# A scan kernel's preparing chain moved a step apart, its first layer's state and y copies moved to ScalarE and TensorE, and a sixth diagonal set of its second layer moved to GpSimd

## The diff under test

In the first layer ScalarE copies the carried states, TensorE adds the image's earlier y into PSUM by a product with the identity (two matmuls of 128 x 512 a step), and ScalarE writes the sum back. In the second layer VectorE's addition of y moves one scan earlier, and GpSimd makes six of the 16 diagonal sets, ScalarE ten, instead of five and eleven. In both layers the preparing chain's parts are moved to other units: each part stands a unit behind the one that it needs, the turning of B now follows the first half of the softplus, and its second half is done in the next step.

```diff
@@ -282,7 +282,7 @@
...
-            return n % 2 == 1 if p == 0 else ly == 1 and n in (0, 7, 9, 11, 13)
+            return n % 2 == 1 if p == 0 else ly == 1 and n in (0, 1, 9, 13, 14, 15)
@@ -321,17 +321,16 @@
...
             def turn_b(s, st):
                 e = s.e
-                e.wait_ge(cr_done, st.p + 1)
+                e.wait_ge(ar_done, 2 * st.p + 1)
                 for j in range(4):
-                    m = e.matmul(ps[:, M0 + 1, NS * j:NS * j + NS], cr[0:32, j * P:j * P + P], ident[0:32, NS:2 * NS],
+                    m = e.matmul(ps[:, M0, NS * j:NS * j + NS], cr[0:32, j * P:j * P + P], ident[0:32, NS:2 * NS],
                                  start=True, stop=True)
                 m.then_inc(bt_ps, 1)
             def dt(s, ly, st):
                 e, w = s.e, lay[ly]
+                e.wait_ge(cr_done, st.p + 1)
                 for h in range(2):
-                    if h == 1:
-                        e.wait_ge(bt_done, st.p + 1)
                     e.matmul(by_block(ps[:, M0 + h, :]), w["wdt"][32:XR, st.kw, h * P:h * P + P], cr[32:XR, :],
                              start=True, stop=True).then_inc(dt_done, 1)
@@ -368,10 +367,18 @@
...
-            def skipped(s, ly, st):
+            def kept(s, st):
                 e, k, c = s.e, st.k, st.c
-                if ly == 1 and k < 2:
+                for h in range(2):
+                    y = ps[:, Y0 + h, :]
+                    y = turned(y) if st.back else y
+                    e.matmul(y.rearrange("p (a b) -> p a b", a=ROWS), ident[:, :], image(k, c)[:, h], start=False, stop=False)
+
+            def skipped(s, st):
+
+                e, k, c = s.e, st.k, st.c
+                if k < 2:
                     for h in range(2):
                         y = ps[:, Y0 + h, :]
                         v = order(1, k, c, h)
@@ -385,7 +392,10 @@
...
-                    s.skipped(ly, st)
+                    if ly == 0:
+                        s.kept(st)
+                    else:
+                        s.skipped(st)
                 e.wait_ge(g_done, i + 1)
                 for u in range(2):
@@ -395,28 +405,28 @@
...
                 s.xproj(ly, its[0], 0)
+                s.dt(ly, its[0])
                 s.turn_b(its[0])
-                s.dt(ly, its[0])
                 s.turn_du(its[0], 1)
                 s.inputs(ly, its[0], 0)
                 if its[1].opens:
                     s.xproj(ly, its[1], 1)
-                    s.turn_b(its[1])
                     s.dt(ly, its[1])
                 for st in its:
                     nx = its[st.it + 1] if st.it + 1 < ITS else None
-                    prep = coming(its, st, 2)
+                    prep, late = coming(its, st, 2), coming(its, st, 1)
                     for n in range(NS):
                         if n + 1 < NS:
                             s.inputs(ly, st, n + 1)
                         elif nx:
                             s.inputs(ly, nx, 0)
-                        if nx and n == 9:
+                        if late and n == 0:
+                            s.turn_b(late)
+                        if nx and n == 10:
                             s.turn_du(nx, nx.p + 1)
-                        if prep and n == 11:
+                        if prep and n == 12:
                             s.xproj(ly, prep, st.it + 2)
-                        if prep and n == 12:
-                            s.turn_b(prep)
+                        if prep and n == 14:
                             s.dt(ly, prep)
                         if n >= 2:
                             s.ysum(ly, st, n - 2)
@@ -471,6 +480,7 @@
...
                 e.activation(ps[:, M0:M0 + 2, :], tmp[:, :, :], ACT.Ln, bias=1.0)
@@ -486,6 +496,23 @@
...
                              ACT.Copy).then_inc(dut_done, 1)
+
+            def keep_y(s, st):
+
+                e = s.e
+                e.wait_ge(ysum_done, NS * (st.it + 1))
+                y = ps[:, Y0:Y0 + 2, :]
+                y = turned(y) if st.back else y
+                e.activation(image(st.k, st.c), y.rearrange("p s (a b) -> p s a b", a=ROWS), ACT.Copy).then_inc(evac, 1)
+
+            def keep_state(s, st, n):
+
+                e, i = s.e, st.it * NS + n
+                if st.last:
+                    return
+                e.wait_ge(scan_done, 2 * i + 2)
+                x = 2 * (i % NHS)
+                e.activation(carry[:, st.k, 2 * n:2 * n + 2], H[:, x:x + 2, T - 1], ACT.Copy).then_inc(carried, 1)
             def decays(s, ly, st, n):
                 e, w, it = s.e, lay[ly], st.it
@@ -518,35 +546,41 @@
...
                     s.copy_rows(its[1])
-                    s.copy_b(its[1])
-                    s.abs_relu(ly, its[1])
-                    s.exp(its[1])
-                    s.log(its[1])
-                    s.square(its[1], 1)
+                    s.abs_relu(ly, its[1], 0)
                 for st in its:
                     nx = its[st.it + 1] if st.it + 1 < ITS else None
-                    prep = coming(its, st, 2)
+                    prep, late = coming(its, st, 2), coming(its, st, 1)
                     for n in range(NS):
                         if n + 2 < NS:
                             s.decays(ly, st, n + 2)
                         elif nx:
                             s.decays(ly, nx, n + 2 - NS)
-                        if nx and n == 9:
+                        if ly == 0 and n:
+                            s.keep_state(st, n - 1)
+                        elif ly == 0 and st.it:
+                            s.keep_state(its[st.it - 1], NS - 1)
+                        if late and n == 0:
+                            s.abs_relu(ly, late, 1)
+                        if late and n == 1:
+                            s.copy_b(late)
+                            s.exp(late)
+                        if late and n == 2:
+                            s.log(late)
+                        if late and n == 3:
+                            s.square(late, st.it + 1)
+                        if ly == 0 and st.it and n == 2:
+                            s.keep_y(its[st.it - 1])
+                        if nx and n == 11:
                             s.copy_du(nx)
-                        if prep and n == 11:
+                        if prep and n == 13:
                             s.copy_rows(prep)
-                        if prep and n == 12:
-                            s.copy_b(prep)
-                        if prep and n == 13:
-                            s.abs_relu(ly, prep)
-                        if prep and n == 14:
-                            s.exp(prep)
                         if prep and n == 15:
-                            s.log(prep)
-                            s.square(prep, st.it + 2)
+                            s.abs_relu(ly, prep, 0)
                         made = built(ly, its, st, n)
                         if made and not by_pool(ly, made[0].p, made[1]):
                             s.diagonal(ly, *made)
+                if ly == 0:
+                    s.keep_y(its[-1])
@@ -585,21 +619,21 @@
...
-                if st.last:
+                if st.last or ly == 0:
                     return
                 e.wait_ge(scan_done, 2 * i + 2)
                 x = 2 * (i % NHS)
-                e.tensor_reduce(carry[:, st.k if ly == 0 else 0, 2 * n:2 * n + 2], H[:, x:x + 2, T - 1:T],
+                e.tensor_reduce(carry[:, 0, 2 * n:2 * n + 2], H[:, x:x + 2, T - 1:T],
                                 axis=mybir.AxisListType.X, op=ALU.add).then_inc(carried, 1)
-            def keep_y(s, ly, st):
+            def keep_y(s, st):
                 e = s.e
                 e.wait_ge(ysum_done, NS * (st.it + 1))
                 y = ps[:, Y0:Y0 + 2, :]
                 y = (turned(y) if st.back else y).rearrange("p s (a b) -> p s a b", a=ROWS)
                 m = image(st.k, st.c)
-                if ly == 1 and st.k == 0:
+                if st.k == 0:
                     e.tensor_copy(m, y).then_inc(evac, 1)
                 else:
@@ -618,14 +652,15 @@
...
+                        if ly == 1 and st.it and n == 2:
+                            s.keep_y(its[st.it - 1])
                         s.scan(ly, st, n, 1)
-                        if st.it and n == 2:
-                            s.keep_y(ly, its[st.it - 1])
-                        if prep and n == 3:
+                        if prep and n == 6:
                             s.softplus_max(prep)
-                        if prep and n == 4:
+                        if prep and n == 7:
                             s.softplus_add(prep)
-                s.keep_y(ly, its[-1])
+                if ly == 1:
+                    s.keep_y(its[-1])
         class Pool:
@@ -691,11 +726,11 @@
...
                     prep = coming(its, st, 1)
-                    if prep:
-                        s.small(prep)
                     for n in range(NS):
                         s.weigh(st, n)
-                        if nx and n == 3:
```

(30 more changed lines are left out.)

## The computation

```python
def step(h, inp):
    u_i, d_i, b_i, c_i = inp
    dA = jnp.exp(d_i[..., None] * A)
    h = h * dA + (d_i * u_i)[..., None] * b_i[:, None, :]
    y = jnp.einsum('gdn,gn->gd', h, c_i)
    return (h, y)
...
delta = jax.nn.softplus(delta + delta_bias[None, :, None])
_, ys = jax.lax.scan(step, h0, (u_t, d_t, B_t, C_t))
...
y = ys[:, 0].reshape(b, h, w, D_INNER) + jnp.transpose(ys[:, 1].reshape(b, w, h, D_INNER), (0, 2, 1, 3)) + ...
```

## Where the time went without the edit

| what | value |
|---|---|
| median of three runs | 20131.81 us (20113.42 to 20149.92) |
| profiled execution | 20132.21 us, span 20130.4 us |
| busy in the span | PE 80%, PEld 41%, DVE 62%, ACT 71%, POOL 56% |
| first layer, 200 to 1400 us: units of POOL L680 | 443 |
| first layer: idle of POOL before L680, and before L658 | 66.8 us and 13.2 us |
| second layer, 1800 to 3300 us: units of POOL L680 | 474 |
| second layer: idle of DVE before its scans (L578) | 206.3 us and 23.6 us |
| second layer: ACT waits for PE at L437, L487, L442 | 116.3, 61.8 and 32.6 us |

### Profiler output for the unedited kernel

One profiled execution on the slowest core, in us unless ns is written; L12 is line 12 of the kernel. 1 busy time (PEld: TensorE's weight loads), 2 busy tenths in 40 slices (PEclk: granted clock), 3 DMA queues, 4 the chain that ended last, 5 costly groups with the idle time before them and its releaser, 6 DMA issues. The chain is left out here.

```text
span 20130.4 us, 708368 instructions
## 1 busy us (share of the span) xinstructions
PE 16154.8 (80%) x314884; PEld 8223.1 (41%) x314884; DVE 12469.6 (62%) x15168; ACT 14277.2 (71%) x22263; POOL 11187.4 (56%) x5731
## 2 busy tenths in 40 slices
PE   8888888667888888766888888766788888866666
PEld 4554443223554444223454444322455444422232
DVE  8997886104997888201898788510599788810132
ACT  5666776996665777898666677799666577789732
POOL 6995895002995889000898689400499589800000
PEclk9999999888999999888999999888899999988877
DMA  1111221000111222000111122100111122200023
GB/s 52 58 57 42 62 69 39 0 0 27 60 58 40 63 66 67 2 0 9 54 59 48 54 62 67 29 0 0 38 58 58 39 65 67 57 0 0 22 88 113
DMA packets 491538, 881.29 MB, mean 44 GB/s; under 512 B 106272, under 2 KB 107944, under 8 KB 485040
## 3 DMA queue, kind: packets, MB, share of 16 engines
q1 hardware_dynamic: 488624, 837.99, 13.8%
HBM read 639.47 MB, written 30.41 MB: 33 GB/s over the span
## 5 line engine op out<-in xcount | busy, mean ns | idle before, releaser
L680 POOL TENSOR_TENSOR arena<-arena 128x1024 f32<-128x1024 f32 x4096 | 9578.2, 2370 | 816.9 <-DVE arena L578 364.6
L578 DVE TENSOR_TENSOR_SCAN arena<-arena,ps 128x512 f32<-128x512 f32 x7168 | 8730.4, 1265 | 1067.8 <-issue 431.6
L501 ACT ACTIVATE arena<-arena,na 128x512 f32<-128x512 f32 x8192 | 5673.8, 719 | 2356.2 <-DVE arena L578 2304.0
L367 PEld LDWEIGHTS ps<-arena 64*64 64x64 f32 x262144 | 4509.4, 142 | 4075.1 <-DVE arena L578 2121.3
L391 PE MATMUL ps<-arena,pair 128*64 128x512 f32 x16384 | 4916.5, 664 | 1054.8 <-DVE ypad L607 632.5
L367 PE MATMUL ps<-arena 64*64 64x64 f32 x262144 | 5081.3, 229 | 363.7 <-DVE arena L578 285.4
L1201 ACT ACTIVATE arena<-V,row_bias 128x2048 f32<-128x2048 f32 (+3 forms) x3072 | 4535.6, 1564 | 135.1 <-PE ps L1136 124.6
L1136 PE MATMUL ps<-arena,w2pick 128*32 128x512 f32 x18432 | 2578.0, 702 | 1501.9 <-ACT arena L1210 937.7
L1256 POOL TENSOR_TENSOR arena<-arena,before 128x512 f32<-128x512 f32 x128 | 148.3, 1159 | 5436.2 <-ACT arena L1210 5436.2
L1235 DVE COPY arena<-ps 128x512 f32<-128x512 f32 x576 | 384.3, 688 | 4075.9 <-PE ps L1153 4075.4
L1136 PEld LDWEIGHTS ps<-arena,w2pick 128*32 128x32 f32 x18432 | 602.6, 124 | 3213.6 <-issue 2145.3
(11 more groups left out here) (210 smaller groups left out, 10751.1 us busy)
## 6 DMA issues: line engine op xcount, KB each, us to landing
arena<-c_rows_dram SPq DMA_DIRECT2D x4096, 128.0 KB
arena<-arena SPq DMA_DIRECT2D x640, 256.0 KB
arena<-in_u_dram SPq DMA_DIRECT2D x64, 1024.0 KB, 7.4
xT<-residual_dram SPq DMA_DIRECT2D x12, 2048.0 KB, 7.8
residual_dram<-xT SPq DMA_DIRECT2D x8, 2048.0 KB, 6.3
xT<-in_xT_dram SPq DMA_DIRECT2D x4, 2048.0 KB, 8.2
out_dram<-xT SPq DMA_DIRECT2D x4, 2048.0 KB, 6.3
c_rows_dram<-arena SPq DMA_DIRECT2D x320, 16.0 KB, 1.5
```

Source lines behind the costliest of these rows:

```text
L367: m = e.matmul(b[HP * x:HP * x + HP, u, at:at + HP], duT[HP * r:HP * r + HP, it % 2, j, g * HP:g * HP + HP], D[HP * r:HP * r + HP, 2 * q + ...
L501: e.activation(decay[:, j % NA, :], turned(d) if st.turn_b else d, ACT.Exp, scale=w["na"][:, st.kw, g, q:q + 1]).then_inc(a_ready, 1)
L578: e.tensor_tensor_scan(H[:, 2 * (i % NHS) + h, :], decay[:, j % NA, :], b_pair(i)[:, h, :], first, ALU.mult, ALU.add).then_inc(scan_done, 1)
L680: e.tensor_tensor(G[:, 2 * (i % NGS):2 * (i % NGS) + 2, :], H[:, 2 * (i % NHS):2 * (i % NHS) + 2, :], c.to_broadcast([P, 2, T]), ALU.mult) ...
```

## Forecast, written ahead of the run

Different engines bound the stages: VectorE and GpSimd nearly full in the first layer, GpSimd and handover waits in the second. Gains of 218 and 294 us, together 512 us less, gave 19,620 us, between 19,340 and 19,930.

## Measured

The edit hardly moved the run time (+0.24%).

The kernel became a little slower: 20177.06 us, median of 14 runs (20159.77 to 20188.16), against 20125.08 us before (median of 14); the ratio is 1.0024 with a 95% interval of 1.0017 to 1.0032. The forecast was 19,620 us.

The account below looks back on a forecast made before the run.

Parts of the forecast that it names:

- TensorE had room for the products: First layer: TensorE gains two matmuls like those of 850 ns, 1.7 us a step, and has room for them.
- the second layer would gain 294 us by the spread handovers: Second layer: spreading the preparing chain removes ScalarE's handover waits (116.3 and 32.6 us); 2.3 us a step, 128 x 2.3 = 294.
- the first layer had 1.7 us a step to win, with GpSimd as the next limit: First layer: GpSimd's 40.3 us a step caps the gain at 3.0 us; 1.7 taken, 128 x 1.7 = 218 us.
- 3.7 us a step leave VectorE: First layer: saving states (55.0 us) and adding y (48.8 us) leave VectorE, 103.8 us over 27.7 steps.
- the sixth set costs 0.63 us a step on GpSimd, 81 us: Second layer: a sixth diagonal set adds 0.63 us a step on GpSimd, making its floor 46.7 us.
- The way to slower that was named: First layer: each scan waits for a ScalarE state copy, 457 us; total about 20,200 us; chance of slower 0.08.

## Review

### Why the prediction was wrong

The main cause of the outcome: in the first layer the two identity products that add the earlier y on TensorE stand right behind the turning of du (delta times u, which TensorE transposes for the inputs of the next step), a piece of up to 4.7 us (1.09 + 3.60) in TensorE's program order, and the next unit's inputs wait behind it. VectorE, freed of work, waits 85.7 us of 1200 for these inputs where it had waited 2.4, and GpSimd runs dry behind it. With the same products in two halves, ahead of the sums of units 6 and 7, around the pause in which TensorE waits for GpSimd to make du, the kernel took 19908.93 us instead of 20177.06; with the products left out, so that the directions' y are not summed, it took 19965.1.

Of the 557 us between the forecast of 19,620 and the measured time, about 266 lie in the first layer (218 less forecast, 48 more by the length of its stages) and about 288 in the second (294 less forecast, 6 less by the length of its stages and of the stretch ahead of them). The products explain the first part; the second has its own failed step below.

**That TensorE had room for the products: the step that failed.** Two things were wrong. The products were priced at 1.7 us a step, from a row of 60 instructions of 850 ns that were 4 a step and not 2; they took 2.75 us on average, 3.60 in the steps that read by columns. And the room was given without a number: TensorE was busy for 133.39 us of 150, but what counts is how long one piece may be before the two slots of inputs run out. TensorE does its matmuls in the order of the program, as the Trainium skill has it (TensorE: Matmul & The Clock Gate, "Step-by-step"); the trace agrees: in the step read, the inputs that VectorE waits for begin at 738.56 us, behind the products that began at 734.03. With one half each ahead of the sums of units 3 and 12, where TensorE does not wait for GpSimd, the kernel took 19952.56 us, 224 us less than the changed kernel, where the halves at units 6 and 7 take off 268. So it is the one long piece behind the turning of du that costs, and using GpSimd's own pause is the smaller part. Whether the split or the distance from the turning of du does it was not separated.

**That the second layer would gain 294 us by the spread handovers: wrong, the second step that failed.** ScalarE's waits for TensorE at the handovers were read as time that the units lose. They shrank by 132 us in 1500, and ScalarE's wait for VectorE's scans grew by 128: it had slack, and the wait moved. With GpSimd's five diagonal sets as before and all else changed the kernel took 20084.25 us; its step in the second layer was 50.06 us, against 50.71 in the kernel before and 50.74 with six sets (means between ScalarE's copies of du, from the trace). So the moved chain and the earlier addition of y bring 0.65 us a step there, where 2.9 (2.3 and the 0.63 for the sixth set) was assumed.

**That the first layer had 1.7 us a step to win, with GpSimd as the next limit: right in size, in part by luck.** With the products in halves the first layer's stage fell from 1376.0 us in the kernel before to 1320.2, 4 x 55.8 = 223 us, against 218 forecast for this layer. The gain was there; the changed kernel didn't get it. But the forecast put all of it down to the work that leaves VectorE, and the moved chain, counted for the second layer alone, has a large share. Of the 7.0 us that four steps gain (4 x 55.8/32), 3.5 lie at units 12 and 13 of the third direction, where the chain stood: 4.22 and 4.03 us from product to product before, 2.32 and 2.40 with the halves. Units 14 and 15 of that direction lose 1.3 us again.

**That 3.7 us a step leave VectorE: too much.** Its busy time fell by 308 us, 2.4 a step. The 55.0 us of the state copies overlap with the scans in the records; with the copies alone back on VectorE its busy time in 1200 us rose by 21.7. VectorE would then have needed 38.4 us a step and not 37, still less than GpSimd's 40.3, so this did not decide the outcome.

**That the sixth set costs 0.63 us a step on GpSimd, 81 us: right.** Taking it off, with the other five in their old places, gave 93 us back. It is the second cost of the change, and in the second layer it cancels the moved chain's gain.

**The way to slower that was named, ScalarE's state copies in the loop of slots: did not happen.** VectorE waits 12.6 us of 1200 for them, and with them back on VectorE the kernel took 20195.06 us, 18 us more.

What stays open: with y alone put back on VectorE the first layer's stage took 1382.5 us (mean of four), 6.5 us more than before, though the states had left VectorE. The times between GpSimd's products point to du: in the kernel before, its 2.5 us on GpSimd stood at unit 3, right behind the loss of 0.97 us at unit 2 (second direction), and gave VectorE time to catch up; in the changed kernels du stands at unit 6, and units 2 and 3 lost 0.12 and 1.24 us. That is a reading of the trace and was not tried by itself. Nor was it tried which of the remaining waits ends last in the second layer, where GpSimd stands idle for about a tenth of the time in the kernel before, in the changed one and in that with five sets.

### What to carry to other kernels

When slots of two or three buffers tie engines together, work moved to an engine with a low busy share is priced by the longest piece that comes of it in that engine's program order, with what already stands ahead of it, against the slack that the slots give, and not by its share. Here halves that stood apart cost nothing, and they did best around a pause in which that engine waits for the one that sets the pace. A wait that goes away is a gain only if somebody was waiting for that engine: where another wait of the same engine grows by as much, as here by 128 us for 132, the engine had slack.

### What the runs showed of the hardware

The same identity product takes different times by the order in which it reads the image. All its instructions in the changed kernel, with shortest, median and longest time:

```profile
L376 PE MATMUL ps<-ypad,ident x512: 592/940/1107, 173.8 to 15775.0; 128*128 128x512 f32 x171
```

In the two directions that read positions in sequence a record takes about 592 ns, in the two that read down columns, 64 words apart, about 1035 ns. The Trainium skill (SBUF — State Buffer, the note on cachelines in the section on the DMA port swizzle) says that an access pattern which leaves a 16-byte line at each element pays for it; the trace agrees, with 1035 against 592 ns.

And the kernel was faster with the products in halves (19908.93 us) than without them (19965.1 us). The first layer's stretch, 200 to 1400 us, first without them, then in halves:

```profile
200.00:1400.00 1200.00, 1080.38 (x31554) 626.39 (x31552) 1103.12 (x933) 881.97 (x1912) 1164.75 (x524) 0.97 0.20 60
```

```profile
200.00:1400.00 1200.00, 1143.27 (x32082) 629.05 (x32082) 1117.73 (x946) 892.91 (x1925) 1180.47 (x532) 1.00 0.20 61
```

Without the products TensorE stood idle in the pauses for GpSimd and its granted clock was 0.97 on the mean, most of the stretch at the upper level of 2.4 GHz and some at 1.2; with work in those pauses it was 1.00, the upper level throughout, and GpSimd got 532 instructions done instead of 524. The records of the turning of du, which follows such a pause, took 324 ns on the mean without the products and 280 with the halves. That the clock is the reason is a reading of these rows and was not tried by itself.
